# First attention of a two-layer block: scores of two heads together over 64 rows each, one maximum and one copy per pair of heads

**Trace summary.** How to read it: one execution, slowest core, us unless ns; L and a number is a source line. 1 busy time by engine, 2 the same in 40 slices (tenths; PEclk the granted TensorE clock), 3 DMA queues, 4 the chain that set the end, 5 groups by cost and what they waited for, 6 DMA issues and landing times. The chain is left out here.

```text
span 1722.3 us, 34468 instructions
## 1 busy us (share of the span) xinstructions
PE 1453.1 (84%) x11780; PEld 1310.6 (76%) x11780; DVE 1144.8 (66%) x2793; ACT 1075.2 (62%) x2658; POOL 500.8 (29%) x531
## 2 busy tenths in 40 slices
PE   1899989999999999994499999225999999839998
PEld 1688878888888888884499999114888888729998
DVE  6577787878787878774354444363777777656666
ACT  3677676767676776661588888113888888622222
POOL 4111222222222222223456665680122122130000
PEclk9899999999999999997699999656999999959999
DMA  4211111001111111000666763317877887241100
GB/s 153 90 34 34 39 38 30 30 22 38 39 39 36 39 36 39 6 6 13 235 222 235 240 223 124 93 39 130 167 135 142 147 149 145 34 162 64 47 12 20
DMA packets 100337, 151.88 MB, mean 88 GB/s; under 512 B 25942, under 2 KB 86942, under 8 KB 99878
## 3 DMA queue, kind: packets, MB, share of 16 engines
q1 hardware_dynamic: 96070, 143.11, 31.0%
q0 software_dynamic: 4096, 6.57, 1.4%
HBM read 124.24 MB, written 41.91 MB: 96 GB/s over the span
## 5 line engine op out<-in xcount | busy, mean ns | idle before, releaser
L963 ACT ACTIVATE a_probs<-a_ps_scores,a_minus_max 100x361 f32<-100x361 f32 x256 | 144.5, 564 | 141.3 <-DVE a_minus_max L1030 137.5
L1030 DVE TENSOR_REDUCE a_minus_max<-a_ps_scores 100x1 f32<-100x361 f32 x256 | 135.8, 531 | 87.4 <-PE a_ps_scores L840 84.2
L1591 DVE TENSOR_REDUCE a_minus_max<-a_ps_scores 100x1 f32<-100x361 f32 x256 | 133.2, 529 | 77.0 <-PE a_ps_scores L1417 74.7
L1064 DVE SCALAR_TENSOR_TENSOR a_keys<-a_ps_ring,bias_cols,a_keys 64x362 fp32r<-64x362 f32 x256 | 152.2, 595 | 16.9 <-ACT a_keys L976 11.3
L1521 ACT ACTIVATE a_probs<-a_ps_scores,a_minus_max 100x361 f32<-100x361 f32 x256 | 147.1, 576 | 21.8 <-DVE a_minus_max L1591 21.1
L976 ACT ACTIVATE a_keys<-a_ps_ring,bias_cols 64x362 fp32r<-64x362 f32 x256 | 142.1, 555 | 21.1 <-PE a_ps_ring L105 16.8
L103 PE MATMUL a_ps_ring<-a_ctxT_hi,a_wk_hi 128*128 128x362 f32 x320 | 123.1, 385 | 33.4 <-DVE a_keys L1064 18.0
L984 ACT ACTIVATE a_queries_high<-a_ps_ring,bq_scaled 64x200 fp32r<-64x200 f32 (+1 forms) x288 | 116.3, 404 | 22.3 <-PE a_ps_ring L105 17.8
L1426 PE MATMUL a_ps_probsT<-identity,a_probs 100*121 100x100 f32 x768 | 120.6, 266 | 3.1 <-DVE a_probsT L1597 2.9
L1426 PEld LDWEIGHTS a_ps_probsT<-identity,a_probs 100*121 100x121 f32 x768 | 115.7, 186 | 7.4 <-issue 6.1
L848 PE MATMUL a_ps_probsT<-identity,a_probs 100*121 100x100 f32 x768 | 120.4, 266 | 0.0
(11 more groups left out here) (376 smaller groups left out, 4683.6 us busy)
## 6 DMA issues: line engine op xcount, KB each, us to landing
e_w_raw<-in_moe_w_dram SPq DMA_DIRECT2D x80, 512.0 KB, 6.4
a_keys_stacked<-keys_scratch SPq DMA_DIRECT2D x96, 181.0 KB
moe_x_scratch<-in_ctxT_dram SPq DMA_DIRECT2D x16, 1008.0 KB
a_ctx_raw<-in_ctxT_dram SPq DMA_DIRECT2D x33, 361.0 KB, 7.5
e_gate<-gates_scratch SPq DMA_DIRECT2D x4, 1600.0 KB, 6.9
keys_scratch<-a_kT_hi SPq DMA_DIRECT2D x16, 362.0 KB, 8.3
keys_scratch<-a_kT_lo SPq DMA_DIRECT2D x16, 362.0 KB, 9.1
e_x_rows<-moe_x_scratch SPq DMA_DIRECT2D x20, 256.0 KB, 2.8
```

What stands on the lines that cost most here:

```text
L963: act.activation(probs[h % 4][:, 0:SC], s_ps[h % 2][0:S, 0:SC], ACT.Exp, bias=minus_max[:, h % 4:h % 4 + 1], accum_out=row_sum[:, local, h ...
L1030: dve.tensor_reduce(minus_max[:, h % 4:h % 4 + 1], s_ps[h % 2][0:S, 0:SC], AX.X, ALU.max, negate=True).then_inc(neg_max, 1)
L1064: ins = dve.scalar_tensor_tensor(out=keys[HALF[1 - side], 2 * c + side, :], in0=bank[rows, 0:CM], scalar=biases["K"][rows, c:c + 1], in1=k ...
L1591: dve.tensor_reduce(minus_max[:, h % 4:h % 4 + 1], s_ps[score_bank(local, h)][0:S, 0:SC], AX.X, ALU.max, negate=True).then_inc(neg_max, 1)
```

**Starting point.**

| what | number |
|---|---|
| median of three runs | 1723.02 us |
| the profiled execution | 1724.04 us, span 1722.3 us |
| the first attention, its loop over heads | about from 80 to 740 us of the span |
| 200 to 400 us: PE busy | 187.72 us |
| 200 to 400 us: VectorE (DVE) busy | 154.88 us |
| 200 to 400 us: ScalarE (ACT) busy | 143.16 us |
| 200 to 400 us: granted TensorE clock | 0.97 |

**Computes.**

```
# two layers, each: x = x + tanh(g) * attention(layernorm(x), ctx); x = x + tanh(g) * experts(layernorm(x))
# x: 16 batches x 100 tokens x 256;  ctx: 16 x 361 x 256
# first attention (the stage that is changed): 16 heads of 64
q = (layernorm(x) @ Wq + bq).reshape(b, 100, 16, 64)
k = (ctx @ Wk + bk).reshape(b, 361, 16, 64)
v = (ctx @ Wv + bv).reshape(b, 361, 16, 64)
scores = einsum('bqhd,bkhd->bhqk', q, k) / 8
attn = softmax(scores, axis=-1)
out = einsum('bhqk,bkhd->bqhd', attn, v).reshape(b, 100, 1024) @ Wo + bo + residual
out = layernorm(out) * ln_gamma + ln_beta
# then a router with top-2 of 8 experts, the experts, a second attention, a second expert layer
```

**Change tried.** Keys and queries are kept as the projection leaves them: 128 rows of a chunk are two heads of 64 rows, with a high and a low tile for each. ScalarE writes the high part of a chunk with one instruction of 128 rows (before: two of 64 rows for keys, four of 64 rows for queries), VectorE the low part with one (before: two, for keys and for queries; the diff shows the keys'). The scores of both heads of a pair are made at the even step, by six matmuls over 64 rows each, three passes alternating between the lower and the upper 64 rows of the array, each side to a bank of its own. One maximum instruction reads both banks, and one copy instruction moves the transposed probabilities of both heads; the exponentials stay one per head. The scores of a pair wait for both exponentials of the pair before. The choice of experts in the router is cut into three pieces, at steps 3, 4 and 5 instead of all at step 4.

```diff
-        pT = [sb(f"probsT{k}", [KR, KT, S]) for k in range(4)]
+        pT = [sb(f"probsT{k}", [KR, 2, KT, S]) for k in range(2)]
...
-        keys = sb("keys", [P, H, CM], F32R)
-        queries_high = sb("queries_high", [P, H, 2 * S], F32R)
-        queries_low = sb("queries_low", [P, H, 2 * S], F32R)
+        keys = parts("keys", [P, CH0, CM])
+        queries = parts("queries", [P, CH0, 2 * S])
...
-        s_ps = [ps(f"ps_scores{k}") for k in range(2)]
-        t_ps = [ps(f"ps_probsT{k}") for k in range(2)]
+        s_both, t_both = (ctx.enter_context(nc.psum_tensor(n + k, [P, 2, 512], F32)) for k in ("ps_scores", "ps_probsT"))
+        s_ps, t_ps = ([x[:, k, :] for k in range(2)] for x in (s_both, t_both))
...
             def scores_of(name, pair, local, h):
...
-                wait(pe, exped, g - 1)
-                out, cols = s_ps[h % 2][0:S, 0:CM], slice(local * S, (local + 1) * S)
-                pe.matmul(out, queries_high[:, h, cols], keys[:, h, :], start=True, stop=False)
-                pe.matmul(out, queries_low[:, h, cols], keys[:, h, :], start=False, stop=True).then_inc(scores, 1)
...
+                wait(pe, exped, g)
+                cols = slice(local * S, (local + 1) * S)
+                for n_pass, (q, k) in enumerate(((0, 0), (1, 0), (0, 1))):
+                    for side, rows in enumerate(HALF):
+                        ins = pe.matmul(s_ps[side][0:S, 0:CM], queries[q][rows, c, cols], keys[k][rows, c, :],
+                                        start=n_pass == 0, stop=n_pass == 2)
+                        if n_pass == 2:
+                            ins.then_inc(scores, 1)
...
             def turn(name, pair, local, h):
-                back = lagged(name, local, h, 2)
-                if back is not None:
-                    pe.wait_ge(copied, G(pair, *back) + 1)
+                wait(pe, copied, G(pair, local, h) // 2)
...
-                    if name != "tail":
+                    if name != "tail" and h % hpc == 0:
                         scores_of(name, pair, local, h)
...
                 if j.kind == "K":
-                    for side, rows in enumerate(HALF):
-                        ins = act.activation(keys[rows, 2 * c + side, :], bank[rows, 0:CM], ACT.Identity,
-                                             bias=biases["K"][rows, c:c + 1])
+                    ins = act.activation(keys[0][:, c, :], bank[:, 0:CM], ACT.Identity, bias=biases["K"][:, c:c + 1])
                 elif j.kind == "Q":
-                    for side, rows in enumerate(HALF):
-                        for to in HALF:
-                            ins = act.activation(queries_high[to, 2 * c + side, at:at + m], bank[rows, 0:m],
-                                                 ACT.Identity, bias=biases["Q"][rows, c:c + 1])
+                    ins = act.activation(queries[0][:, c, at:at + m], bank[:, 0:m], ACT.Identity,
+                                         bias=biases["Q"][:, c:c + 1])
...
             def maximum(pair, local, h):
-                dve.wait_ge(scores, g + 1)
-                wait(dve, exped, g - 3)
-                dve.tensor_reduce(minus_max[:, h % 4:h % 4 + 1], s_ps[h % 2][0:S, 0:SC], AX.X, ALU.max,
+                dve.wait_ge(scores, g + 2)
+                wait(dve, exped, g - 2)
+                dve.tensor_reduce(minus_max[:, h % 4:h % 4 + 2], s_both[0:S, :, 0:SC], AX.X, ALU.max,
                                   negate=True).then_inc(neg_max, 1)
...
             def copy_turned(pair, local, h):
-                dve.tensor_copy(pT[h % 4][:], t_ps[h % 2][0:KR, 0:KT * S].rearrange("k (t s) -> k t s", s=S))\
+                dve.tensor_copy(pT[h // 2 % 2][:], t_both[0:KR, :, 0:KT * S].rearrange("k a (t s) -> k a t s", s=S))\
                    .then_inc(copied, 1)
...
-                    for side, rows in enumerate(HALF):
-                        ins = dve.scalar_tensor_tensor(
-                            out=keys[HALF[1 - side], 2 * c + side, :], in0=bank[rows, 0:CM],
-                            scalar=biases["K"][rows, c:c + 1], in1=keys[rows, 2 * c + side, :].bitcast(F32),
-                            op0=ALU.add, op1=ALU.subtract)
+                    ins = dve.scalar_tensor_tensor(out=keys[1][:, c, :], in0=bank[:, 0:CM],
+                                                   scalar=biases["K"][:, c:c + 1], in1=keys[0][:, c, :].bitcast(F32),
+                                                   op0=ALU.add, op1=ALU.subtract)
...
+                        if h == CHOOSE_AT - 1:
+                            routing.mix_lang(dve, older)
                         if h == CHOOSE_AT:
                             routing.choose(dve, older)
+                        if h == CHOOSE_AT + 1:
+                            routing.mark(dve, older)
```

More of the change, by code:

```diff
@@ L592, in link, with mix_lang @@
         wait_apart(dve, (self.chain, self.LINKS * b + k))
-    def choose(self, dve, b):
+    def mix_lang(self, dve, b):
         halves = self.logit[:, 0:E].rearrange("s (a e) -> s a e", e=4)
@@ L604, in choose @@
                                          self.lang[:, None, 1:4].to_broadcast([S, 2, 3]), ALU.add), b, 4)
+    def choose(self, dve, b):
         self.link(dve, dve.max(self.top[:], self.logit[:, 0:E]), b, 5)
@@ L608, in choose, with mark @@
         self.link(dve, dve.tensor_copy(self.index_f[:], self.index[:, 0:2]), b, 7)
+    def mark(self, dve, b):
         self.link(dve, dve.tensor_tensor(self.hit[:], self.t.iota[:, None, :].to_broadcast([S, 2, E]),
@@ L749, in attention0 @@
         SPLIT_AT, LANG_AT, CHOOSE_AT, RANKS_AT, SCATTER_AT, HIGH_AT = 14, 2, 4, 8, 10, 4
-        n_pads = 4 + 2
+        n_pads = 4
         block = ctx.enter_context(nc.Block())
@@ L831, in scores_of @@
                 c, g = h // hpc, G(pair, local, h)
[L832 to L836, removed]
-                wait(pe, exped, g - 1)
-                out, cols = s_ps[h % 2][0:S, 0:CM], slice(local * S, (local + 1) * S)
-                pe.matmul(out, queries_high[:, h, cols], keys[:, h, :], start=True, stop=False)
-                pe.matmul(out, queries_low[:, h, cols], keys[:, h, :], start=False, stop=True).then_inc(scores, 1)
+                k_job = plan.latest(name, pair, (local, h), "K", c)
+                pe.wait_ge(job_dve, plan.count(k_job, "dve"))
+                q_job = plan.latest(name, pair, (local, h), "Q", c)
+                pe.wait_ge(job_dve, plan.count(q_job, "dve"))
+                wait(pe, exped, g)
[6 more added lines that the diff above has]
+                            ins.then_inc(scores, 1)
             def turn(name, pair, local, h):
                 pe.wait_ge(exped, G(pair, local, h) + 1)
-                back = lagged(name, local, h, 2)
-                if back is not None:
-                    pe.wait_ge(copied, G(pair, *back) + 1)
+                wait(pe, copied, G(pair, local, h) // 2)
                 for k in range(KT):
@@ L852, in values @@
             def values(name, pair, local, h):
-                pe.wait_ge(copied, G(pair, local, h) + 1)
+                pe.wait_ge(copied, G(pair, local, h) // 2 + 1)
                 if h % hpo == 1:
@@ L862, in values @@
                         g = h - 1 + side
-                        ins = pe.matmul(o_ps[rows, at:at + S], V[:, k, g, :], pT[g % 4][:, k, :],
+                        ins = pe.matmul(o_ps[rows, at:at + S], V[:, k, g, :], pT[h // 2 % 2][:, side, k, :],
                                         start=k == 0, stop=k == KT - 1)
@@ L889, in _ @@
             pool.wait_ge(pads, 4)
-            for side in range(2):
-                pool.memset(queries_low[HALF[1 - side], side::2, :].bitcast(F32), 0.0).then_inc(pads, 1)
-            pool.wait_ge(pads, n_pads)
             pool.tensor_scalar(gamma[:], gamma[:], t.tanh_g[:, 0:1], None, ALU.mult).then_inc(scaled, 1)
@@ L960, in probabilities @@
                 g = G(pair, local, h)
-                act.wait_ge(neg_max, g + 1)
+                act.wait_ge(neg_max, g // 2 + 1)
                 wait(act, turned, g - 3)
@@ L1035, in copy_turned @@
                 dve.wait_ge(turned, g + 1)
-                wait(dve, av, (g - 4) // 2 + 1)
-                dve.tensor_copy(pT[h % 4][:], t_ps[h % 2][0:KR, 0:KT * S].rearrange("k (t s) -> k t s", s=S))\
+                wait(dve, av, g // 2 - 1)
+                dve.tensor_copy(pT[h // 2 % 2][:], t_both[0:KR, :, 0:KT * S].rearrange("k a (t s) -> k a t s", s=S))\
                    .then_inc(copied, 1)
@@ L1071, in read @@
                     at = S * (half or 0)
[L1072 to L1077, removed]
+                    ins = dve.scalar_tensor_tensor(out=queries[1][:, c, at:at + m], in0=bank[:, 0:m],
+                                                   scalar=biases["Q"][:, c:c + 1],
+                                                   in1=queries[0][:, c, at:at + m].bitcast(F32),
+                                                   op0=ALU.add, op1=ALU.subtract)
                 elif j.kind == "OP":
@@ L1115, in part @@
```

(4 more changed lines are left out.)

**Outcome.** New time over old: 0.9776, so faster.

The changed kernel took 1683.89 us (median of four runs, 1682.11 to 1687.25) against 1722.55 us (median of four runs): a ratio of 0.9776, 95% interval 0.9758 to 0.9794. That is 39 us less, where 53 us less were forecast; the profiled execution took 1682.11 us, its span is 1680.4 us.

What follows compares the result with a forecast made beforehand. The prediction took TensorE as the limit in the loop over heads, with gaps from ring banks VectorE had not yet read. Its sum: 1723 - 22 (scores) - 25 (waits) - 6 (prologue) = 1670 us, range 1648 to 1700 us.

Steps and rivals of the forecast that it cites:

- Three passes in place of four matmuls save 22 us of scores: Score matmuls, loop over heads: halves assumed side by side, a pair costs 0.51 us, not 0.68; 22 us less over 128 pairs.
- Waits fall by 25 us: TensorE's waits for VectorE's low parts (three largest, 26 us) and smaller ones: 25 us gone through fewer instructions and cut router chain.
- The start, the time until the first score, gains 6 us: Prologue: one of ScalarE's four instructions stays for each of seven query jobs; 8.5 us less ScalarE time, 6 us counted.
- The wait of a pair's scores for both exponentials before it does not bind: New wait in the loop: its chain makes some 3.5 us against a pair's period of about 5 us, so should not bind.
- Joint maximum and copy are off the path: Joint maximum and copy in the loop: claimed off the path, with no gain counted for them.
- The cut of the router's chain: Router's chain on VectorE, cut up: one of the reasons given for the 25 us of waits counted as gone.

**Why the forecast hit, though several of its steps did not hold.**

The main cause of the measured 39 us is the shorter writing of keys and queries: one ScalarE instruction of 128 rows in place of two or four of 64, one VectorE instruction in place of two. With these alone, in the kernel before, it took 1656.3 us (67 us less); with the old number of instructions put back into the changed kernel it took 1735.3 us. The rest of the change, above all the scores in two halves, gives some 28 us back. The forecast had the largest gain, the waits, nearly right. That the time lay within its range is in part luck, since errors of both signs met: a gain on the scores that was a loss, and a gain from the clock that the sum did not hold.

- **Three passes in place of four matmuls save 22 us of scores: wrong, the sign too.** The halves do overlap, as assumed, and the middle passes start 0.16 us apart. But the sum priced every pass by the distance between score matmuls that follow one another over the same 128 rows, and left out the change of the array's division. The first pass takes 0.25 us until the second, and the third 0.26 us until the transposes, where the last score matmul took 0.17; so three passes cost 0.67 us, about the 0.68 us at which the four matmuls were priced. Beside them, going into the scores costs 0.09 us more (0.20 against 0.11 us), and the first of the three transposes 0.10 us more. At the odd step the transposes pay the same 0.10 us, since they now follow the product with the values, made 64 columns of the array at a time, and no longer scores over 128 rows; this part is moved and not new, as before it was the first score matmul that stood behind the values and took 0.25 us in place of 0.17. Over the loop the score matmuls fell from 99.0 to 85.6 us, the transposes rose from 68.1 to 88.3 us, and the instructions just before scores from 17.5 to 29.4 us: 18.7 us more in all. The lower clock before hides a part of it: in the kernel before with the short writes alone, whose clock is as full as the changed kernel's, the same sum gives 96.6, 63.8 and 17.7 us, so the changed kernel takes some 25 us more. With scores over 128 rows in the changed kernel, four matmuls for each pair, the time was 1661.1 us, 23 us less. Matmuls over 128 rows make the reference's scores only from stacked keys, as in the kernel before (there the queries' low parts stand over zeros, so two matmuls make the three products, and not four), and the short writes do not leave them stacked; so this run, like the one with the short writes alone, prices a part of the work and is no replacement.
  The Trainium skill, "TensorEngine Tiling (Array Packing)", section "Key Properties", says that changing the tiling mode drains the engine, while a change of tile within a mode does not. The trace agrees: 0.09 us into the halves, 0.09 us out of them.
- **Waits fall by 25 us: right, and short of the whole.** TensorE's idle time in the loop fell from 41.1 to 10.5 us, by 30.6.
- **The clock was missing from the sum.** Before, in every two batches, two waits of 1.1 us stood one behind the other, and with the second the granted clock went to 1.2 GHz for about 6.8 us: key matmuls 0.30 us apart, not 0.17. Its mean over 600 us of the loop was 0.97, after it was 1.00: six falls of 6.8 us to half the clock, some 20 us of work at full clock. No run changed the clock by itself; that it hangs on waits is read from its coming and going with them in the runs: it fell with the long writes put back (0.98) and twice, at about 157 and 246 us, with one maximum and one copy for each head, and stayed full with the short writes alone. Which waits bring it down stays open: a lone one of 2.0 us before did not, and with one maximum and one copy for each head a wait of 0.84 us came with a fall twice and without one five times.
- **The start, the time until the first score, gains 6 us: too small by half.** The first score came 11.9 us earlier (68.9 against 80.8 us). The forecast counted ScalarE's time for queries alone, and not VectorE's for keys nor the lower clock there, 0.85 from 60 to 100 us against 1.00 after, some 6 us of work. TensorE's waits between 45 us and the first score fell from 7.0 to 3.4 us. With the long writes put back into the changed kernel the first score came at 78.8 us.
- **The wait of a pair's scores for both exponentials before it does not bind: right, 1.9 us in all, none of it between 90 and 670 us.** It has little room: with the long writes put back it was the largest wait, 17.4 us.
- **Joint maximum and copy are off the path: wrong by some 10 us.** With one instruction for each head again the changed kernel took 1693.5 us. VectorE comes later to the ring banks: waits for the output projection's and the queries' banks went from 6.7 to 12.3 us between 50 and 720 us, and the clock fell twice early in it. The cut of the router's chain, forecast as part of the gain from waits, gave nothing: 1684.5 us without it.

Loop and start together, in the profiled runs: 30.6 us of idle and 11.9 us of start gained, 18.7 us lost to the division of the array, and some 22 us gained in the remaining matmuls, which do the same work and in which only the clock is seen to differ; 46 us in all. With the short writes alone, at full clock, these matmuls took 20 us less than before as well. The stages behind, which do the same in both, took 3.7 us more in the changed kernel's profiled run; across the other runs they differ by as much, and no cause was sought.

**What to carry to other kernels.**

Before counting small matmuls that share the array as one pass, price what stands before and behind them: each change between the whole array and parts of it cost about 0.1 us here, and a transposition that had its weights loaded under its predecessor lost that too. Where an engine's instructions cost by their length and not by their rows (a chunk of keys took ScalarE 558 ns over 128 rows here, 555 ns over 64), write all 128 rows at once: that was the gain here, and it came through the waits of another engine. When waits go, look whether the granted clock had been falling behind them; its return was worth some 20 us here, beside 30.6 us of waits.

**What the runs showed of the hardware.**

In these kernels loads of weights were hidden only within one division of the array. The weight loads of the changed kernel with its scores over all 128 rows, and then those of the changed kernel itself (start and length in us, engine, line, instruction; PEld is TensorE loading weights):

```profile
400.18 0.17 PEld L845 LDWEIGHTS a_ps_scores<-a_keys_hi,a_queries_lo 128*100 128x100 f32 x1
400.34 0.46 PEld L853 LDWEIGHTS a_ps_probsT<-identity,a_probs 100*121 100x121 f32 x3
```

```profile
403.14 0.16 PEld L845 LDWEIGHTS a_ps_scores<-a_keys_lo,a_queries_hi 64*100 64x100 f32 x2
403.56 0.39 PEld L854 LDWEIGHTS a_ps_probsT<-identity,a_probs 100*121 100x121 f32 x3 [0.25 <-issue]
```

Over 128 rows the transposes' first load starts at 400.34 us together with the last score matmul, 0.16 us before the transposes; behind the halves it starts at 403.56 us, with the transposes themselves, and the row shows 0.25 us without any load. Between 100 and 660 us of the changed kernel there are 413 such changes without a wait, into the halves and out of them, into the products with the values and out of them; at each the first load starts within 0.003 us of its own matmul. The Trainium skill, "TensorE: Matmul & The Clock Gate", Part 3, says that loads overlap running matmuls only where the rows of the array differ, though it also names a buffer for weights in the background; over 128 rows the load at 400.18 us starts with the score matmul before its own, on the same rows of the array, so here the measurement decides.

Instructions over 64 and over 128 rows took the same time: on ScalarE 555 and 558 ns for a chunk of keys, 423 and 428 ns for 200 columns of queries; on VectorE 595 and 585 ns for the keys' low parts.
